# Order of the first loads in a vision-transformer kernel: image 0's pixels, token weights, q/k/v weights, image 1's pixels, other weights

## The edit

The load of image 0 is issued ahead of the token weights. The q/k/v weights follow the token weights, the load of image 1 follows them, and the later weights come after that. The image loads ahead of the first step run from -5 on instead of -7; no transfer is added, dropped or resized, and no other engine's program is touched.

```diff
                 load_expert(0)
 
+            first = Image(sp, 0, 0)
+            load_x(first, 0)
             sp.dma_start(tok_gam, tokGamma).then_inc(tok_in, 16)
             sp.dma_start(tok_raw, tokW).then_inc(tok_in, 16)
             sp.dma_start(tok_bet, tokBeta).then_inc(tok_in, 16)
 
             def step(im):
                 load_x(im, 6)
-                if im.stands_at(-LEAD_IN):
-                    load_weights()
-                if im.stands_at(1 - LEAD_IN):
+                if im.stands_at(-5):
                     load_later_weights()
                 if im.stands_at(0):
                     begin_experts()
                 save_h1(im, -2)
                 save_y2(im, -2)
 
-            for n in range(-LEAD_IN, 4):
+            load_weights()
+            for n in range(-5, 4):
                 step(Image(sp, n, n % 4))
             over_images(sp, step)
```

## What the kernel has to compute

```python
# tokens
x_cat = x + (four copies of x, padded and shifted by 8 pixels)
t = x_cat cut in 16 x 16 patches, reshaped to (64, 196, 768)
t = (t - mu) * rsqrt(var + EPS) * gamma + beta
h = einsum('bnp,dp->bnd', t, W) + b
# attention on layernorm(h)
q, k, v = split(layernorm(h) @ qkv_weight.T, 12 heads of 16)
q = _layer_norm(q) * SCALE; k = _layer_norm(k)
h = h + (softmax(q @ k.T) @ v) @ proj_weight.T
# experts on layernorm(h)
scores = softmax(mean(x, axis=1) @ Wg.T); expert = argmax(scores)
h = h + scores[expert] * (gelu(x @ W1[expert] + b1) @ W2[expert] + b2)
```

## Baseline

| what | value |
|---|---|
| median time, three runs | 1404.12 us |
| the profiled execution: time, span of its trace | 1406.41 us, 1404.6 us |
| share of the span, PE / DVE / ACT / POOL | 93% / 82% / 73% / 61% |
| PE busy in 0 to 100 us, granted clock | 68.29 us, 0.85 |
| PE busy in 200 to 400 us, granted clock | 194.24 us, 1.00 |
| PE busy in 1060 to 1404 us, granted clock | 340.54 us, 1.00 |
| loads of one image: opposite and own pixels | 675.0 KB and 588.0 KB |

### One profiled run, no edit

How to read it: one execution, slowest core, us unless ns; L and a number is a source line. 1 busy time by engine, 2 the same in 40 slices (tenths; PEclk the granted TensorE clock), 3 DMA queues, 4 the chain that set the end, 5 groups by cost and what they waited for, 6 DMA issues and landing times.

```text
span 1404.6 us, 44796 instructions
## 1 busy us (share of the span) xinstructions
PE 1311.6 (93%) x14888; PEld 1109.6 (79%) x14888; DVE 1149.2 (82%) x3391; ACT 1032.0 (73%) x2383; POOL 853.8 (61%) x914
## 2 busy tenths in 40 slices
PE   4878999999999999999999999998749999999998
PEld 3666777777777777877777777777549999999998
DVE  3677888888888888888888888889757777777776
ACT  1557888888888888888888888897735555555554
POOL 5979989889889888899898898974110000000000
PEclk9889999999999999999999999999759999999999
DMA  4344433423333333233333333310232333233232
GB/s 155 112 141 131 129 102 99 135 95 106 127 99 116 113 99 132 97 101 133 97 111 121 99 127 101 101 59 26 66 89 81 84 85 91 81 88 89 82 89 74
DMA packets 76575, 142.66 MB, mean 102 GB/s; under 512 B 10887, under 2 KB 59241, under 8 KB 76491
## 3 DMA queue, kind: packets, MB, share of 16 engines
q1 hardware_dynamic: 76524, 142.02, 32.4%
HBM read 109.86 MB, written 32.11 MB: 101 GB/s over the span
## 4 chain that ended last, share of the span: by engine, by line
PE 78%; DVE 8%; issue 3%; ACT 2%; POOL 2%; DMA 0%; DVEq 0%; SPq 0%; POOLq 0%; ACTq 0%
PE bank L1901 22%; PE bank L1931 14%; PE bank L2301 14%; PE bank L2031 10%; PE bank L1993 5%; PE bank L2045 5%; PE bank L2011 4%; PE bank L1954 3%; ACT arena L783 1%; PE bank L2058 1%; DVE bank L1330 1%; PE bank L1942 1%; DVE arena L1407 1%; DVE bank L1298 1%; DVE arena L1414 1%
## 5 line engine op out<-in xcount | busy, mean ns | idle before, releaser
L1901 PE MATMUL bank<-arena 128*128 128x196 f16 (+3 forms) x3200 | 384.7, 268 | 7.0 <-DMA arena<-y_scratch 3.4
L802 ACT ACTIVATE arena<-bank 98x392 f32<-98x392 f32 x768 | 339.2, 499 | 57.7 <-PE bank L2011 57.7
L1901 PEld LDWEIGHTS bank<-arena 128*128 128x128 f16 (+2 forms) x3200 | 298.1, 110 | 67.2 <-issue 42.3
L1931 PE MATMUL bank<-arena 128*98 128x193 f32 x1536 | 281.4, 332 | 28.1 <-ACT arena L783 21.6
L1931 PEld LDWEIGHTS bank<-arena 128*98 128x98 f32 x1536 | 244.0, 166 | 40.6 <-issue 39.7
L2301 PE MATMUL bank<-arena 128*98 128x192 f16 x2304 | 221.0, 246 | 0.0
L2301 PEld LDWEIGHTS bank<-arena 128*98 128x98 f16 x2304 | 198.8, 124 | 0.0
L546 POOL TENSOR_TENSOR arena<-arena 128x1260 f32<-128x1260 f32 x64 | 184.4, 2881 | 14.2 <-DMA arena<-in_own 14.2
L2031 PE MATMUL bank<-arena 98*32 98x196 f32 x3072 | 171.9, 342 | 7.0 <-DVE arena L1382 4.7
L1135 ACT ACTIVATE arena<-arena 128x392 f16<-128x392 f32 x192 | 101.8, 530 | 103.9 <-PE bank L2301 103.8
L565 POOL TENSOR_TENSOR arena<-arena 128x1176 f32<-128x1176 f32 x64 | 173.4, 2709 | 0.1
(11 more groups left out here) (119 smaller groups left out, 2193.1 us busy)
## 6 DMA issues: line engine op xcount, KB each, us to landing
arena<-in_opposite SPq DMA_DIRECT2D x64, 675.0 KB, 4.1
arena<-in_own SPq DMA_DIRECT2D x64, 588.0 KB, 5.2
h_scratch<-arena SPq DMA_DIRECT2D x64, 147.0 KB
arena<-h_scratch SPq DMA_DIRECT2D x64, 147.0 KB
out<-arena SPq DMA_DIRECT2D x64, 147.0 KB
y_scratch<-arena SPq DMA_DIRECT2D x128, 49.0 KB, 1.9
y_scratch<-arena SPq DMA_DIRECT2D x64, 98.0 KB, 2.1
arena<-y_scratch SPq DMA_DIRECT2D x64, 98.0 KB, 2.4
```

The costliest lines, as they stand in the source:

```text
L802: last = act.activation(prob[h], S[h % 4][0:T, 0:2 * G], ACT.Exp, scale=HD ** 0.5 / (S_QK * S_QK))
L1901: last = pe.matmul(dst, left(x_half, w_half, chunk, slice(0, rows)), right(x_half, w_half, chunk, slice(0, rows)), start=(n == 0), stop=(n ...
L1931: last = pe.matmul(X[0:T, j * (D + 1):(j + 1) * (D + 1)], xcat[s][:, c, j * T:(j + 1) * T], tok_full[:, c], start=(c == 0), stop=(c == CB ...
```

## Measured

The kernel needs nearly the same time, 0.15% less.

The changed kernel takes 1402.72 us (median of 20 runs, 1400.8 to 1404.31), against 1404.83 us for the kernel before in the same comparison (20 runs). The ratio is 0.9985 with a 95% interval of 0.9979 to 0.9992: about 2.1 us saved, under half of the 4.7 us forecast.

A forecast was written before the change was run, and what follows sets the result against it. The change acts on the start-up alone, where the fold of the weights ends last: remainders at 26.0 instead of 30.72 us, 4.7 us saved and kept nearly whole. Predicted 1399.0 us, range 1393 to 1404.

The forecast's parts named there:

- the remainders of the q/k/v weights would end last: Start-up: the fold of the weights ends last, after the square sums; remainders start at 26.0 instead of 30.72 us.
- the token weights would come 3.8 us later: Start-up loads: token weights wait for 1.26 MB more, taken as 3.8 us; VectorE's row moves from 5.39 to 9.2 us.
- The 300 GB/s of the estimate: Load queue at start-up: estimated rate once it runs, making 1.26 MB about 4 us, against 5.8 us at 219 GB/s.
- the rest of the weights' path would keep its durations: Start-up weights path: end of the fold moves from 20.4 to 24.2 us; ScalarE's 1.86 us rounding then ends near 26.0 us.
- the saving would reach the end nearly whole, with nothing for the clock: Start-up to kernel end: the 4.7 us saved lasts nearly whole; less half-clock time counted as nothing, only added to the range.
- The 97% on which the forecast built: From 200 us on: TensorE is busy 97% of the time, so what the start saves should reach the end.
- image 1 lands while GpSimd is busy: Start-up loads: image 1 arrives while GpSimd still works on image 0; no size given.

## Review

### Why the prediction gave twice the saving that was measured

The change puts image 0's pixels ahead of the token weights and image 1's pixels ahead of the later weights; the forecast was 4.7 us saved, and 2.1 us (1.1 to 3.0 by the interval) were measured. The sum of the forecast, taken from the median of 1404.12 us, gives 1399.4 us; the 1399.0 us put down are 0.4 us less, without a term for them. Below, the remainders are what rounding left of the folded q/k/v weights: once VectorE has them, image 0's q/k/v products can follow.

**The main cause.** What was saved comes from image 1's place. Put alone into the kernel before, that part gives 1402.57 us, the changed kernel's 1402.72 within the noise: GpSimd's wait of 3.50 us for image 1, which held back image 0's square sums, is gone. Image 0 ahead of the token weights alone gives 1406.28 us, against 1404.98 us before, no saving: GpSimd is done with image 0 early, waits 8.32 us for image 1, and the square sums come as late as before.

What is missing from the forecast is that image 0's early load lengthens the path of the weights, which ends last once image 1 is early. The token weights land 2.8 us later, and then GpSimd, which has its pixels early, runs beside VectorE's first two instructions and adds 2.6 us to them (1.36 + 0.47 us became, with their gap, 8.19 to 12.65 us instead of 5.39 to 7.26 us). With GpSimd held until these two were done, and nothing else changed, the kernel took 1400.41 us, 2.3 us less, of which a change of TensorE's granted clock has a part; with the token weights first again and image 1 still early, 1400.54 us. So against image 1's place alone, the remainders start only 0.9 us earlier in the changed kernel (27.26 against 28.14 us) and the first q/k/v product 0.3 us (32.89 against 33.23 us).

**That the remainders of the q/k/v weights would end last: right.** The forecast named the fold of the weights as the new bound, at 26.0 us; it is the bound, at 27.26 us, where before it was the square sums and 30.72 us.

**That the token weights would come 3.8 us later: high for this trace, not the miss.** They came 2.8 us later (8.19 against 5.39 us). The 300 GB/s of the estimate were low; the queue ran at about 400 GB/s once under way. But in the two other traces with image 0 loaded first, VectorE started on them at 8.56 and 9.19 us, 3.2 and 3.8 us later, so a single trace fixes this term only to about 1 us.

**That the rest of the weights' path would keep its durations: this step failed.** The forecast shifted the fold from 20.4 to 24.2 us with every instruction as long as before. It ended at 25.3 us: 24.2, less 1.0 for the earlier token weights, less 0.5 for TensorE's first product (3.71 against 4.18 us), plus 2.6 for the two slowed VectorE instructions. ScalarE's rounding, 1.9 us, then came out as forecast. The remainders started 3.46 instead of 4.7 us earlier.

**That the saving would reach the end nearly whole, with nothing for the clock: failed as well, as far as one trace of each shows.** Of 3.46 us at the remainders, 2.9 us were left at the first q/k/v product (32.89 against 35.82 us), and 2.3 us from about 140 us on, through to 900 us. The first step is seen in the clock. Before, TensorE waited 6.37 us and was then at half clock from 20 to 25 us (windows view, the 0.50 is the granted clock):

```profile
20.00:25.00 5.00, 4.38 (x14) 3.96 (x15) 0.37 (x1) 2.95 (x7) 1.50 (x2) 0.50 0.99 389
```

There it still had 2.5 us to wait for GpSimd afterwards. Now it waits 4.93 us after its early work and is at half clock in 30 to 35 us, where its transposes of image 0 are on the path. The same line in the kernel before and in the changed one:

```profile
33.81 0.73 PE L1954 MATMUL bank<-arena 98*128 98x98 f32 x6 [1.67 <-DVE arena L1280]
```

```profile
30.36 1.24 PE L1955 MATMUL bank<-arena 98*128 98x98 f32 x6 [4.93 <-DVE arena L1281]
```

The forecast had counted nothing for the clock and hoped for a gain. Of the later 0.6 us, about 0.4 us went between 125 and 142 us, where the granted clock was 1.00 in both traces; why stays open. The 97% on which the forecast built holds for 200 to 400 us; between the phases, from 1,000 to 1,060 us, TensorE was busy for only 39.16 of 60 us, at a granted clock of 0.62 before and 0.72 after, and there single traces drift apart by some 3 us.

**That image 1 lands while GpSimd is busy: right but for 0.40 us, and it is worth more than the sentence said.** GpSimd's wait for it fell from 3.50 to 0.40 us. Because image 0's squares are folded behind image 1's first sum in GpSimd's program, this wait stood on the path of image 0.

### What to carry to other kernels

Before moving a load forward, look at what its arrival starts: an engine off the path that starts early can slow one that is on it, and the durations of the instructions it then overlaps have to be forecast again. An engine's next wait matters too: an early first input is worth nothing if the same engine then waits longer for the second. And the two halves of a reordering are worth timing apart; here one half brought all of the gain that was measured, and loading image 0 earlier seemed to pay only where GpSimd did not run beside VectorE's first two instructions (1400.4 and 1400.5 us, against 1402.6 us with image 1's part alone; the intervals overlap, so this is not shown).

### What the runs showed of the hardware

Where VectorE's first two instructions and GpSimd's sums overlapped, they did not slow each other gradually; they took turns. In the changed kernel GpSimd's first sum ended at 9.11 us (6.27 + 2.84); the gamma product, started at 8.19 us, ended at 10.32 us, 1.2 us behind that, where it takes 1.36 us alone. GpSimd's second sum, started at 9.19 us, then took 3.14 us instead of 2.15 and ended at 12.33 us, and the copy of 0.47 us, started at 10.36 us, ended at 12.65 us, 0.32 us behind that. With GpSimd held, or with no pixels for it yet, the two VectorE instructions took 1.36 and 0.47 us. By the Trainium skill, page "SBUF — State Buffer", section "Who interferes with whom", VectorE and GpSimd share one pair of ports: a VectorE instruction with two SBUF inputs waits against a GpSimd one that reads SBUF, a copy, which can run in a mode that takes both pairs of ports, waits against GpSimd too, and the one that starts second is blocked until the first is done. Counted from the end of the other engine's instruction, with the duration that each has alone, the ends in this trace agree with that to within 0.2 us.

TensorE's granted clock in the start-up changed with the order of the loads. In 30 to 35 us it was 0.50 (1.2 GHz) in the changed kernel, after a wait of 4.93 us in which it had nothing to do, and 1.00 (2.4 GHz) with GpSimd held, after a wait of 2.12 us. With image 0 early and image 1 late it was 0.50 there as well, after a wait of 5.07 us; with the token weights first it was 0.66, though TensorE had waited only 1.67 us, so the wait just before does not give the clock alone. At half clock the transposes of image 0 took 1.24 us, at full clock 0.73 us. Where work at half clock ends before something else is ready, as before the change at 20 to 25 us, it costs little; the same clock a few microseconds later was on the path.
